# Softmax denominators of the multi-head layers: three transposes of the output in place of six narrow matmuls

### What is the reference?

```python
qkv = x_norm.reshape(b, n, c) @ w_qkv + b_qkv      # the first layer has no norm
q, k, v = jnp.split(qkv, 3, axis=-1)               # each to (b, n, 8, 16)
attn = jnp.einsum('bqhd,bkhd->bhqk', q, k) * scale
attn = jax.nn.softmax(attn, axis=-1)
out = jnp.einsum('bhqk,bkhd->bqhd', attn, v).reshape(b, n, c)
x = x + (out @ w_out + b_out).reshape(b, h, w, c)
```

### Which lines change?

The selection matrix `den_sel` (4 columns) and the two GpSimd instructions that set it go. The denominators come out of full transposes of the output against the identity, 128 columns for each of 3 query tiles, and the reciprocal reads every 32nd column from the 16th on. A float32 matmul shows as two TensorE instructions in the trace, a transpose as one.

```diff
--- before.py
+++ after.py
-        den_sel = sb("den_sel", [P, HG], F32)
...
-        N_CONST = 9
+        N_CONST = 7
...
-            constant(nc.gpsimd.memset(den_sel[:], 0.0))
...
-            constant(nc.gpsimd.affine_select(out=den_sel[:], in_=den_sel[:], compare_op=ALU.not_equal, fill=1.0,
-                                             base=-DH, pattern=[[-HCOL, HG]], channel_multiplier=1))
...
             def invert(n):
                 dve.wait_ge(den_ready, n + 1)
-                nc.vector.reciprocal(den_inv[:], Z[:, 0:COMBOS]).then_inc(inv_ready, 1)
+                nc.vector.reciprocal(den_inv[:].rearrange("p (t j) -> p t j", j=HG), Z[:, 0:QC].rearrange("p (t j r) -> p t j r", j=HG, r=HCOL)[:, :, :, DH]).then_inc(inv_ready, 1)
...
                 pe.wait_ge(*bank2_free(("den", n)))
                 pe.wait_ge(o_copied, n + 1)
                 for t in range(QT):
-                    mm = nc.tensor.matmul(Z[:, t * HG:(t + 1) * HG], o_sb[:, t * P:(t + 1) * P], den_sel[:], start=True, stop=True)
+                    mm = nc.tensor.transpose(Z[:, t * P:(t + 1) * P], o_sb[:, t * P:(t + 1) * P], ident[:])
                 mm.then_inc(den_ready, 1)
```

### What does the profiler show before the change?

The page is one execution under the profiler, slowest core; times in us unless marked ns, Lnnn a source line. Parts: engine busy times, 40 slices in busy tenths (PEclk is TensorE's granted clock), DMA queues, the critical chain, the costliest instruction groups (busy, mean ns, idle before and its releaser), DMA issues. The chain is left out here.

```text
span 5185.6 us, 90841 instructions
## 1 busy us (share of the span) xinstructions
PE 4921.5 (95%) x36096; PEld 1985.6 (38%) x36096; DVE 4089.4 (79%) x5804; ACT 3334.6 (64%) x4562; POOL 531.1 (10%) x970
## 2 busy tenths in 40 slices
PE   4999999999999999999999999999699999999998
PEld 1223233322322323232332233222366666666665
DVE  4999998999999999999999999997355555555554
ACT  0777877777777777777777777878344444444443
POOL 3010001001001101100110110000110111011000
PEclk9999999999999999999999999999899999999999
DMA  3001000100100100010010001000000000000001
GB/s 69 1 1 29 2 1 15 15 1 8 22 1 1 22 8 1 12 18 2 1 24 6 2 15 15 1 2 1 7 1 1 1 1 1 1 1 1 1 1 37
DMA packets 49164, 45.64 MB, mean 9 GB/s; under 512 B 13410, under 2 KB 43364, under 8 KB 48740
## 3 DMA queue, kind: packets, MB, share of 16 engines
q1 hardware_dynamic: 48740, 39.83, 4.5%
HBM read 6.17 MB, written 4.72 MB: 2 GB/s over the span
## 5 line engine op out<-in xcount | busy, mean ns | idle before, releaser
L460 ACT ACTIVATE probs<-S 128x768 f32<-128x768 f32 x3456 | 2668.1, 810 | 818.1 <-PE S L702 798.8
L497 DVE TENSOR_REDUCE max_part<-M 128x2 f32<-128x1024 f32 (+1 forms) x1862 | 2266.1, 1217 | 198.0 <-PE M L665 194.5
L712 PE MATMUL O<-probs,v 128*32 128x384 f32 x13824 | 1475.4, 499 | 0.6 <-ACT probs L460 0.5
L665 PE MATMUL M<-ks,qs 48*128 48x512 f16 (+1 forms) x5760 | 1279.4, 366 | 107.7 <-DVE max_part L497 72.9
L507 DVE TENSOR_REDUCE max_part<-M 128x1 f32<-128x512 f32 (+1 forms) x1460 | 993.8, 681 | 51.7 <-PE M L665 51.7
L702 PE MATMUL S<-qs,ks 50*128 50x384 f16 x6912 | 988.6, 327 | 2.6 <-ACT probs L460 2.3
L665 PEld LDWEIGHTS M<-ks,qs 48*128 48x128 f16 x5760 | 320.6, 93 | 1472.8 <-DVE max_part L497 942.0
L1119 DVE TENSOR_REDUCE mxp<-S 128x2 f32<-128x1024 f32 (+1 forms) x432 | 400.4, 955 | 442.8 <-PE S L1281 432.5
L1300 PE MATMUL O<-prT,va 128*128 128x384 f32 x1728 | 685.7, 487 | 0.0
L1073 ACT COPY prT<-Tb 128x384 f32<-128x384 f32 x432 | 206.6, 478 | 603.4 <-PE Tb L1289 603.4
L702 PEld LDWEIGHTS S<-qs,ks 50*128 50x128 f16 x6912 | 347.0, 94 | 376.7 <-ACT probs L460 269.7
(11 more groups left out here) (130 smaller groups left out, 2039.8 us busy)
## 6 DMA issues: line engine op xcount, KB each, us to landing
ks<-k_part SPq DMA_DIRECT2D x192, 72.0 KB, 2.6
qs<-q_part SPq DMA_DIRECT2D x192, 72.0 KB, 2.7
qs<-neg_rows SPq DMA_DIRECT2D x384, 1.5 KB
out_dram<-X SPq DMA_DIRECT2D x4, 1152.0 KB, 10.2
wqkv<-in_L_conv_Wqkv_dram SPq DMA_DIRECT2D x1, 192.0 KB
wqkv<-in_L_conv_w_qkv_dram SPq DMA_DIRECT2D x1, 192.0 KB
wo<-in_L_conv_Wo_dram SPq DMA_DIRECT2D x8, 8.0 KB
wo<-in_L_conv_w_out_dram SPq DMA_DIRECT2D x8, 8.0 KB
```

The costliest lines, as they stand in the source:

```text
L460: nc.scalar.activation(probs[:, kt % 2, 2 * hp:2 * hp + 2, :], S[:, 2 * hp:2 * hp + 2, 0:QC], ACT.Exp, scale=UNLIFT).then_inc(exp_done, 1)
L497: nc.vector.tensor_reduce(out, of, axis=AX.X, op=ALU.max).then_inc(a_done, 1)
L665: yield nc.tensor.matmul(M[:, bank, w * keys:(w + 1) * keys], qs[rows, r % 2, g, qc, pair, t * P:(t + 1) * P], ks[rows, r % 2, 2 * g + pai ...
L712: mm = nc.tensor.matmul(O[j * HCOL:(j + 1) * HCOL, 0:QC], v[:, r % 2, kt, g * HG + j, :], probs[:, kt % 2, j, :], start=(kt == 0), stop=(k ...
```

### What were the times without the change?

| | |
|---|---|
| time, median of 3 runs | 5190.75 us (5186.3 to 5190.78) |
| the profiled execution | 5187.36 us, span 5185.6 us, granted clock 0.994 |
| TensorE matmul, busy | 4921.5 us (95%) |
| VectorE, busy | 4089.4 us (79%) |
| ScalarE, busy | 3334.6 us (64%) |
| GpSimd, busy | 531.1 us (10%) |
| reciprocal of the denominators (L519) | 96 times, median 221 ns |

### Did it help?

About level: a run takes 0.37% less time than it did.

The changed kernel takes 5169.28 us (median of 6 runs, 5167.79 to 5169.84) against 5187.72 us for the kernel before in the same comparison: 18.4 us less, a ratio of 0.9963 with a 95% interval of 0.995 to 0.9975.

The account below looks back on a forecast made before the run. VectorE's maxima were taken to pace most multi-head steps, TensorE's order of work the denominator step. Saving 0.28 us in 96 groups, 27 us, plus about 1 us or nothing for constants, gave 5163 us, between 5155 and 5174.

Parts of the forecast that it names:

- The size of one saving: Denominator step: three transposes hold TensorE 0.48 us where six narrow matmuls take 0.76 us, saving 0.28 us.
- VectorE's idle time is what shrinks: Denominator step: VectorE's 1.03 us wait for the next score products gives up the saving, leaving 0.75 us.
- all 190.1 us: Multi-head layers: VectorE's wait for score products in the denominator step, summed over the layers.
- from each of 96 query groups: Multi-head layers: 0.28 us saved in every query group, 27 us in all, expected to pass whole.
- The reciprocal starts no earlier and costs the same with a stride: Reciprocal on VectorE: mostly behind a maximum, reads 12 values per partition, still 0.22 us even with a stride.
- the way in which the time could have ended slower: Strided reciprocal 0.5 us longer on VectorE: 48 us over 96 groups, ending at about 5212 us; slower: 0.03.
- The two constants fewer: At the kernel's start: two constants fewer to set, bringing about 1 us or nothing.

Follow-up runs that it names:

- the narrow kernel: The kernel before the change, whose denominators come from six narrow matmuls of four columns; 5187.72 us.

### Why was the prediction right in direction and too high in the size of the gain?

The kernel went from 5187.72 to 5169.28 us, 18.4 us less, where 27 us and up to 1 us more had been forecast. The main cause of the gain: at step 2 of a query group TensorE makes the denominators with three instructions and weight loads instead of six, which hold it for 0.48 us instead of 0.76. The saving reaches the time in the 63 steps in which nothing else stands behind the denominators and VectorE waits for TensorE. With plain matmuls of the transposes' own shape, six instructions, the kernel took 5195.72 us instead of 5169.28. A transpose is no cheaper by itself (0.48 / 3 = 0.16 us, against 0.87 / 6 = 0.145 us for an instruction of the plain matmuls), so the gain is in the number of instructions. The columns, 128 where there were four, do not bring it: with six instructions they made the step longer, 2.51 us against 2.41.

- *The size of one saving, 0.76 - 0.48 = 0.28 us, read from three transposes elsewhere in the trace before.* Right. The transposes held TensorE for 0.48 us, and the step with nothing behind the denominators went from 2.41 to 2.13 us.
- *VectorE's idle time is what shrinks, from 1.03 to 0.75 us.* Right where nothing else stands behind the denominators: 0.75 us is what the trace shows. But the prediction took all 190.1 us that VectorE waited for score products in these layers for waits of this step. By the idle times of the two kinds of step, 62 x 1.03 + 32 x 0.35 = about 75 us are, an estimate; the rest belongs to other steps. The sum of the forecast did not use the 190.1.
- *The saving comes "from each of 96 query groups", 27 us.* This is the step that failed. In 63 groups it arrived, 63 x 0.28 = 17.6 us; in 32 it did not (the denominators of the last group are made behind the loop). The count of denominators was taken for the count of steps in which they are on the path. In the 32 groups the schedule puts another pair of score products behind the denominators, and these need banks that VectorE's running maximum still holds. TensorE already stood 0.27 us there before, and stands 0.56 us now: the saving became a wait, and the step stayed at 3.445 us. One such step in the trace before, or the schedule's lines for extra pairs, would have shown it. With the pairs moved away from the denominators the narrow kernel took 5195.46 us and the changed one 5170.47 us, 25.0 us apart by medians, 26.2 by spans and 27.9 by the end of the multi-head layers, close to the 27 us forecast for all groups. That shows the cause, and it says also that the schedule before had been hiding a part of the narrow matmuls' cost.
- *The reciprocal starts no earlier and costs the same with a stride.* Right: in the step with nothing behind the denominators it starts 1.00 us after their first instruction in both kernels, and takes 223 ns against 221. With the stride alone put in, the kernel before took 5189.46 us against 5188.45 without it, a ratio of 1.0001 (0.9991 to 1.001), so the way in which the time could have ended slower did not come about.
- *The two constants fewer bring 1 us or nothing.* Right: at the first exponential of the main loop the changed kernel was 0.2 us ahead (136.3 against 136.5 us).

The forecast of 5163 us lay 6 us below the 5169.28 us measured. The gain was put 9 us too high, as 27 us should have been 17.6; but the sum also started from 5190.75 us, the median of three runs, where six runs give 5187.72. By luck these 3 us offset a part of the error.

### What carries over to other kernels?

Before a saving per step is multiplied by a count, sort the steps by what the program puts behind the instruction that gets shorter: where the next instruction already waits for another engine, as TensorE did for 0.27 us in the 32 steps here, the saving can do no more than lengthen that wait, unless the other engine is done sooner too. Where a schedule puts extra work into some steps and not into others, read one step of each kind. And price a float32 matmul that selects a few columns by its instructions and full-size weight loads before its columns: here, with the data as the side that is loaded, six instructions of four columns held TensorE for 0.76 us, and three transposes of 128 columns, out of which the next read picks what it needs, for 0.48 us.

### What did the runs show of the hardware?

Columns cost little beside instructions with their weight loads. Six float32 instructions with 128 x 128 of data to load held TensorE for 0.76 us when four columns moved through and 0.87 us when 128 did, 0.11 us more; three transposes of 128 columns took 0.48 us. The weight loads of the matmuls are recorded with 192 ns (median) and those of the transposes with 140 ns; these records overlap, since six of 192 ns would make 1.15 us. The transposes of the kernel after:

```profile
L716 PEld LDWEIGHTS M<-ident,o_sb x288: 137/140/145, 175.7 to 3629.2; 128*128 128x128 f32 x144
L716 PE MATMUL M<-ident,o_sb x288: 272/273/331, 175.7 to 3629.3; 128*128 128x128 f32 x144
```

The Trainium skill, page "TensorE: Matmul & The Clock Gate", section "Part 4: PE-mode transpose", gives about 275 ns for a bf16 128 x 128 transpose in one kernel's context; the float32 record here, 273 ns, is close to it. In this stream, though, three followed one another in 0.48 us, 0.16 us each, so the record's length is not what a transpose costs here.
